# VectorE adds the first expert layer's bias, the second layer runs two blocks behind, slots come through a ring of three groups, and the last batch's routing is spread over more blocks

### What is the reference?

```python
x = x + attention(layernorm(x), Wq, bq, Wk, bk)      # v = k, softmax(q k^T * C**-0.5) v
flat = layernorm(x).reshape(-1, D)                   # 2048 tokens, D = 128
gate = softmax(flat @ w_gate.T)                      # 8 experts
topk_scores, topk_idx = top_k(gate, 2)
h = gelu(einsum('td,edh->teh', flat, W1) + b1)       # erf GELU, hidden size 512
y = einsum('teh,ehd->ted', h, W2) + b2
x = x + sum over the two chosen experts of score * y
```

### Which lines change?

`add_b1` is new on VectorE: it reads `up`'s PSUM tile, adds b1 of the expert (f32, broadcast along the tokens) and writes `hb` in SBUF, a ring of two; GELU reads `hb`. The bias product and its selector tile are gone, b1 comes in by one transposition together with the gate weights, and is kept as four f32 columns behind each expert's packed weights, whose row thus shrinks from 2 x 512 + 128 to 2 x 512 + 8 16-bit elements. LAG is 2. The slot ring holds three groups, and a group is loaded two groups ahead at the first block of a group. The routing of batch 3 goes from steps 0 to 5 to steps 1 to 9, and the additions of batches 0 and 1 are split over four steps.

```diff
-    WB = 2 * F + P
+    WB = 2 * F + 2 * HC
     HR = 3
+    XR = 3
+    NROW = E + E * HC
...
-        xg32 = sb("xg", [P, 8, ROW], F32)
+        xg32 = sb("xg", [P, 4 * XR, ROW], F32)
...
+        hb = w1_flat[:, (HR + 3) * F:(HR + 5) * F].rearrange("p (r h) -> p r h", r=2)
+        b1_all = wpk[:, :, 2 * F:WB].bitcast(F32)
...
-        LAG = 1
+        LAG = 2
...
-            jobs = {0: [("out", b, 3)], 2: [("x2", b)], 3: [("lg", b)], 4: [("rk", b)]}.get(i, [])
+            jobs = {0: [("out", b, 3)], 3: [("x2", b)], 4: [("lg", b)], 6: [("rk", b)]}.get(i, [])
...
-                if gq >= 2:
-                    sp.wait_ge(misc_full, misc_no["xg", gq - 2] + 1)
-                    sp.wait_ge(dest_done, gq - 1)
+                if gq >= XR:
+                    sp.wait_ge(misc_full, misc_no["xg", gq - XR] + 1)
+                    sp.wait_ge(dest_done, gq - XR + 1)
...
                 if v >= RW:
-                    sp.wait_ge(up_full, v - RW + 1)
+                    sp.wait_ge(b1_done, v - RW + 1)
...
-                if v == group_first(gq) + 2 and gq + 2 < NF * NQ:
+                if v == group_first(gq) and gq + 2 < NF * NQ:
                     load_slots(gq + 2)
...
             def gelu(v):
 
-                act.wait_ge(up_full, v + 1)
+                act.wait_ge(b1_done, v + 1)
                 if v >= HR:
                     act.wait_ge(down_done, v - HR + 1)
-                act.activation(hf[:, v % HR, :], UP[v % 2], ACT.Gelu, scale=1.0 / WSCALE).then_inc(gelu_done, 1)
+                act.activation(hf[:, v % HR, :], hb[:, v % 2, :], ACT.Gelu, scale=1.0 / WSCALE).then_inc(gelu_done, 1)
...
-                    if i == 1:
+                    if i == 2:
                         ln_apply(b, 1)
-                    if i == 5:
+                    if i == 6:
                         gate_exp(b)
...
+            def add_b1(v):
+
+                dve.wait_ge(up_full, v + 1)
+                if v >= 2:
+                    dve.wait_ge(gelu_done, v - 1)
+                dve.tensor_tensor(hb[:, v % 2, :].rearrange("p (c n) -> p c n", c=HC),
+                                  UP[v % 2].rearrange("p (c n) -> p c n", c=HC),
+                                  wblk[:, v % RW, 2 * F:WB].bitcast(F32).unsqueeze(2).broadcast_to([P, HC, P]),
+                                  ALU.add).then_inc(b1_done, 1)
...
                 for i in range(steps(b)):
+                    for v in todo[i:i + 1]:
+                        add_b1(v)
                     for job in misc_of_step(b, i):
                         empty_misc(job)
-                    if i == 0:
+                    if i == 1:
                         second_stats(b)
                         ln_aggregate(1)
-                    if i == 3:
+                    if i == 4:
                         top_values(b)
                         top_experts()
+                    if i == 5:
                         name_top(b)
                         choose(b)
-                    if i == 4:
+                    if i == 6:
                         count_new(b)
                         add_up()
+                    if i == 7:
                         open_blocks(b)
                         place_experts(b)
                         place(b)
-                    if i == 5:
+                    if i == 8:
                         compare_ends()
+                        gate_weights(b)
+                    if i == 9:
                         name_blocks(1)
-                        gate_weights(b)
...
-                        if v == group_first(gq) + 3 - (group_len(gq) == 3) and gq + 2 < NF * NQ:
-                            name_rows(gq + 2)
-                    if i == NB + 16:
-                        finish(0)
-                        finish(1)
+                        if v == group_first(gq) + 2 and gq + 1 < NF * NQ:
+                            name_rows(gq + 1)
+                    if NB + 14 <= i < NB + 18:
+                        finish((i - NB - 14) // 2, (i - NB - 14) % 2)
...
                 if v >= 2:
-                    pe.wait_ge(gelu_done, v - 1)
+                    pe.wait_ge(b1_done, v - 1)
                 dst, wb = UP[v % 2], wblk[:, v % RW, :]
-                pe.matmul(dst, wb[:, 2 * F:WB], sel[:, :, :].rearrange("p c n -> p (c n)"), start=True, stop=False)
```

More of the change, by code:

```diff
@@ L62, in preln_attention_moe @@
         ones = sb("ones", [P, P], F16)
-        sel = sb("sel", [P, HC, P], F16)
         two = sb("two", [P, P], F16)
@@ L75, in preln_attention_moe @@
         wblk_flat = wblk[:, :, :].rearrange("p r w -> p (r w)")
-        bst = wblk_flat[0:36, 0:4 * E * P].bitcast(F32).rearrange("p (n e h) -> p n e h", n=2, e=E)
-        bst16 = wblk_flat[0:36, 4 * E * P:6 * E * P].rearrange("p (n e h) -> p n e h", n=2, e=E)
+        bst = wblk_flat[0:33, 0:2 * E * P].bitcast(F32).rearrange("p (e h) -> p e h", e=E)
+        bst16 = wblk_flat[0:33, 2 * E * P:3 * E * P].rearrange("p (e h) -> p e h", e=E)
         xt = sb("xt", [P, 3, T, C], F32)
@@ L147, in preln_attention_moe @@
         dest_i = grid_i[:, 480:480 + T]
-        rows = grid_i[0:E, 512:512 + P].bitcast(F32)
+        rows = grid_i[0:NROW, 512:512 + P].bitcast(F32)
         w1_flat = w1[:, :, :].rearrange("p e h -> p (e h)")
@@ L216, in preln_attention_moe @@
         scat = sem("scat")
-        xg_in = [sem("xg_in0"), sem("xg_in1")]
+        xg_in = [sem(f"xg_in{r}") for r in range(XR)]
         dest_done = sem("dest_done")
@@ L220, in preln_attention_moe @@
         up_full = sem("up_full")
+        b1_done = sem("b1_done")
         gelu_done = sem("gelu_done")
@@ L335, in _ @@
             sp.dma_start(w1[:, :, :], W1.rearrange("e d h -> d e h")).then_inc(s_wf[0], 16)
-            sp.dma_start(rows[:, :], w_gate).then_inc(s_rows, 16)
+            sp.dma_start(rows[0:E, :], w_gate).then_inc(s_rows, 16)
+            sp.dma_start(rows[E:NROW, :], b1.rearrange("e (c h) -> (e c) h", h=P)).then_inc(s_rows, 16)
             for b in (1, 2):
@@ L359, in load_slots @@
                 sp.wait_ge(scat, 16 * 8 * 2 * (f + 1))
-                if gq >= 2:
-                    sp.wait_ge(misc_full, misc_no["xg", gq - 2] + 1)
-                    sp.wait_ge(dest_done, gq - 1)
+                if gq >= XR:
+                    sp.wait_ge(misc_full, misc_no["xg", gq - XR] + 1)
+                    sp.wait_ge(dest_done, gq - XR + 1)
                 js = slice(4 * q, 4 * q + group_len(gq))
-                sp.dma_start(xg[:, 4 * (gq % 2):4 * (gq % 2) + group_len(gq), :],
-                             xs[f].rearrange("(j p) c -> p j c", p=P)[:, js, :]).then_inc(xg_in[gq % 2], 16)
+                sp.dma_start(xg[:, 4 * (gq % XR):4 * (gq % XR) + group_len(gq), :],
+                             xs[f].rearrange("(j p) c -> p j c", p=P)[:, js, :]).then_inc(xg_in[gq % XR], 16)
             def fetch_weights(v):
@@ L371, in fetch_weights @@
                     sp.wait_ge(s_wl, E)
-                    sp.wait_ge(s_bl, 2)
+                    sp.wait_ge(s_bl, 1)
                     sp.wait_ge(s_bh, 2)
@@ L376, in fetch_weights @@
                 if v >= RW:
-                    sp.wait_ge(up_full, v - RW + 1)
+                    sp.wait_ge(b1_done, v - RW + 1)
                 e = sp.value_load(exp_i[0:1, f, j:j + 1], min_val=0, max_val=E - 1)
-                sp.dma_start(wblk[:, v % RW, :], wpk[:, bass.ds(e, 1), :].rearrange("p a w -> p (a w)")).then_inc(w_in[v % RW], 16)
+                sp.dma_start(wblk[:, v % RW, :].bitcast(U32),
+                             wpk[:, bass.ds(e, 1), :].bitcast(U32).rearrange("p a w -> p (a w)")).then_inc(w_in[v % RW], 16)
             def load_results(b):
@@ L396, in _ @@
             for r0 in (0, 32):
-                sp.dma_start(bst[r0:r0 + HC, 0, :, :], b1.rearrange("e (c h) -> c e h", h=P)).then_inc(s_bst, 16)
-                sp.dma_start(bst[r0:r0 + 1, 1, :, :], b2.unsqueeze(0)).then_inc(s_bst, 16)
+                sp.dma_start(bst[r0:r0 + 1, :, :], b2.unsqueeze(0)).then_inc(s_bst, 16)
             sp.wait_ge(s_zero, 1)
@@ L474, in _ @@
             pool.iota(blk_i[:, :, :], pattern=[[1, NB], [0, E]], base=0, channel_multiplier=0).then_inc(s_grid, 1)
-            pool.memset(wpk[:, :, 2 * F:WB], 0.0).then_inc(s_wz, 1)
             pool.memset(b2p[:, :, :], 0.0).then_inc(s_wz, 1)
@@ L479, in _ @@
             pool.memset(tri[:, :], 1.0)
-            pool.memset(sel[:, :, :], 0.0)
             link(pool.memset(two[:, :], 0.0))
@@ L484, in _ @@
             for r0 in (0, 32):
-                pool.affine_select(out=sel[:, :, :], in_=sel[:, :, :], compare_op=ALU.not_equal, fill=1.0,
-                                   base=-r0, pattern=[[-1, HC], [0, P]], channel_multiplier=1)
                 link(pool.affine_select(out=two[:, :], in_=two[:, :], compare_op=ALU.not_equal, fill=1.0 / WSCALE,
@@ L506, in rest_bias @@
             def rest_bias():
-                pool.wait_ge(s_b16, 2)
+                pool.wait_ge(s_b16, 1)
                 pool.wait_ge(s_wl, E)
```

(84 more changed lines are left out.)

### What does the profiler show before the change?

One profiled execution on the slowest core, in us unless ns is written; L12 is line 12 of the kernel. 1 busy time (PEld: TensorE's weight loads), 2 busy tenths in 40 slices (PEclk: granted clock), 3 DMA queues, 4 the chain that ended last, 5 costly groups with the idle time before them and its releaser, 6 DMA issues.

```text
span 400.1 us, 7419 instructions
## 1 busy us (share of the span) xinstructions
PE 338.6 (85%) x2522; PEld 176.3 (44%) x2522; DVE 231.2 (58%) x619; ACT 247.6 (62%) x342; POOL 143.0 (36%) x159
## 2 busy tenths in 40 slices
PE   6777888899978989989989899999889997999900
PEld 2511333323323333323323233235779986998900
DVE  5497788677867987877789987853150000001304
ACT  1407779989878975659875768688464543444400
POOL 4994213211027017013006211036237744453450
PEclk9999999999999999999999999999899999999975
DMA  5979001100001101000201420001345754678214
GB/s 144 326 194 214 12 0 29 26 2 0 28 1 27 29 0 55 0 2 0 53 1 40 153 94 2 0 15 70 116 153 195 241 210 143 215 240 295 82 48 155
DMA packets 32863, 36.11 MB, mean 90 GB/s; under 512 B 3090, under 2 KB 23642, under 8 KB 32828
## 3 DMA queue, kind: packets, MB, share of 16 engines
q1 hardware_dynamic: 30332, 30.49, 25.9%
q0 software_dynamic: 2496, 5.15, 3.9%
HBM read 10.71 MB, written 9.25 MB: 50 GB/s over the span
## 4 chain that ended last, share of the span: by engine, by line
PE 48%; DVE 24%; ACT 9%; issue 7%; DMA 6%; POOL 3%; SPq 1%; POOLq 0%; DVEq 0%; ACTq 0%
DVE q_aug L862 13%; PE AV L1246 10%; PE SM L1199 9%; PE ST L1319 8%; PE ST L1234 6%; DMA xg<-xs 3%; ACT probs L760 2%; DVE q_aug L869 2%; PE ST L1298 2%; PE ST L1303 2%; PE ST L1301 2%; PE ST L1302 2%; DVE stats L816 2%; ACT xn L636 2%; POOL xs L529 2%
## 5 line engine op out<-in xcount | busy, mean ns | idle before, releaser
L862 DVE TENSOR_REDUCE q_aug<-SM 128x1 f16<-128x512 f32 x240 | 153.4, 688 | 46.2 <-PE SM L1199 45.2
L760 ACT ACTIVATE probs<-ST 128x1024 f32<-128x1024 f32 x128 | 125.5, 1022 | 37.3 <-PE ST L1234 36.9
L1199 PE MATMUL SM<-kTm,qT 128*128 128x512 f16 x240 | 84.0, 388 | 15.2 <-DVE q_aug L862 10.0
L1234 PE MATMUL ST<-qT,kTm 128*128 128x512 f16 x256 | 76.2, 383 | 5.0 <-ACT qT L642 4.9
L1246 PE MATMUL AV<-probs,v_aug 128*32 128x512 f32 x512 | 68.2, 605 | 3.1 <-ACT avs L752 2.9
L1199 PEld LDWEIGHTS SM<-kTm,qT 128*128 128x128 f16 x240 | 19.8, 97 | 96.0 <-DVE q_aug L862 86.3
L529 POOL DMA_INDIRECT xs<-x2s,pos x32 | 31.6, 986 | 79.5 <-DVE pos L975 70.9
L539 POOL DMA_INDIRECT yt<-w,dest x46 | 44.8, 973 | 37.5 <-ACT w L673 25.9
L665 ACT ACTIVATE w<-ST 128x512 f32<-128x512 f32 x46 | 27.3, 596 | 48.0 <-PE ST L1303 45.4
L1319 PE MATMUL ST<-w 128*128 x368 | 51.9, 285 | 1.3 <-ACT w L665 1.3
L1319 PEld LDWEIGHTS ST<-w 128*128 128x128 f32 x368 | 45.6, 195 | 1.6 <-issue 1.5
(11 more groups left out here) (174 smaller groups left out, 389.8 us busy)
## 6 DMA issues: line engine op xcount, KB each, us to landing
wblk<-wpk SPq DMA_DIRECT2D x46, 288.0 KB, 2.7
xg<-xs SPq DMA_DIRECT2D x10, 260.0 KB, 3.4
xs<-xg SPq DMA_DIRECT2D x4, 520.0 KB, 8.8
w<-L_ffn_W SPq DMA_DIRECT2D x1, 2048.0 KB, 11.3
kTm<-kT SPq DMA_DIRECT2D x32, 64.0 KB, 2.0
probs<-yt SPq DMA_DIRECT2D x4, 512.0 KB, 4.3
xt<-L_attn_x SPq DMA_DIRECT2D x4, 256.0 KB, 6.9
out<-x SPq DMA_DIRECT2D x4, 256.0 KB, 2.3
```

The source lines that it names most:

```text
L760: act.activation(probs[:, n % 4, :, :], ST[:, n % 2, :, :], ACT.Exp, scale=SCALE).then_inc(exp_done, 1)
L862: dve.tensor_reduce(q_aug[:, b % 2, m % 4, m // 4, 24:25], SM[m % 2][:, :], AX.X, ALU.max, negate=True).then_inc(sm_max, 1)
L1199: pe.matmul(SM[m % 2][:, :], qT0[:, b % 2, h // 4, P * (m % 4):P * (m % 4) + P], kTm[:, b % 2, h // 4, h % 4, :], start=True, stop=True).t ...
L1234: mm = pe.matmul(ST[:, n % 2, k % 2, :], kTm[:, b % 2, g, k, P * c:P * c + P], qT1[:, g % 2, :], start=True, stop=True)
```

### How fast was the old version?

| what | value |
|---|---|
| median of the runs | 401.19 us |
| the profiled execution, its span | 400.1 us |
| TensorE (PE) busy | 338.6 us, 85% |
| ScalarE (ACT) busy | 247.6 us, 62% |
| VectorE (DVE) busy | 231.2 us, 58% |
| GpSimd (POOL) busy | 143.0 us, 36% |
| TensorE in 299.7 to 319.1 us | busy 19.4 of 19.4 us |
| TensorE in 319.1 to 336.4 us | busy 14.6 of 17.3 us |
| TensorE in 360.4 to 377.6 us | busy 16.4 of 17.2 us |

### Faster or slower?

The edit saved 4.0% of the run time.

| | before | changed |
|---|---|---|
| median, same chip | 400.46 us (4 runs) | 383.98 us (4 runs, 383.0 to 385.9) |
| ratio, 95% interval | 1 | 0.9595 (0.9543 to 0.9648) |
| the profiled execution, its span | 400.1 us | 382.9 us |
| stage of the experts, first `up` to the end | 124.1 us | 108.9 us |

A forecast was written before the change was run, and what follows sets the result against it. TensorE sets the expert stage's pace; products 9.8, slot waits 3.3 and routing 3.5 us make 16.6 us, less about 1.2 and 1 us: net 14.4 us, plus 0.3 us in attention, gives 386.5 us (8 in 10: 382.5 to 391.5 us).

The forecast's parts named there:

- The product's time in full: Expert stage: the bias product leaves TensorE in all 46 blocks, 45 x 0.22 = 9.8 us gained.
- Waits for slots: Later expert stage: earlier slot group loads remove TensorE's waits of 2.7 us and some 0.8 us; counted as 3.3 us.
- for routing: First 23.7 us of the expert stage, 3.4 us idle, clock 0.93: spreading the last batch's routing gives back about 3.5 us.
- Terms taken as independent: Expert stage: product 9.8 us, slot waits 3.3 us and routing 3.5 us simply added to 16.6 us.
- The way to the other side: VectorE's in-order adds behind slot waits and routing: 2.4 us in each of 12 groups (29 us), 403 us; slower: 0.02.
- Given back at the end: End of the kernel: last result groups leave later relative to TensorE's end, about 1.2 us lost.
- Result ring: GpSimd starts sending about when it does now, so the ring of three result groups may hold ScalarE once, about 1 us.
- Attention: Attention stage: three fewer ScalarE operations, about 0.3 us gained.

### Why was the prediction right?

The forecast was 386.5 us, with 382.5 to 391.5 us for eight in ten. The change took the kernel from 400.5 to 384.0 us, ratio 0.9595 (0.9543 to 0.9648). The gain was 16.5 us where the forecast had 14.7 us. Its mechanism held: TensorE sets the expert stage and the bias product's time comes back. What it lacked is how much its terms hang on each other.

**The main cause** is that 46 bias products of 0.21 to 0.22 us left TensorE, which sets the expert stage, together with a schedule under which no other chain is longer than TensorE's shortened work. The schedule means three things here: the second layer runs two blocks behind the first (the lag), the slots, which are the token rows of a group of blocks, come through a ring of three groups and are loaded earlier, and the last batch's routing is spread over more blocks. Neither part is enough. Four kernels show it, each as a ratio to the kernel before:

| | old schedule | new schedule |
|---|---|---|
| bias product on TensorE | 1 | 0.9792 (0.9747 to 0.9838), 392.8 us |
| bias added by VectorE | 1.0104 (1.0038 to 1.017), 404.7 us | 0.9595 (0.9543 to 0.9648), 384.0 us |

The move of the bias is worth 8.8 us under the new schedule (392.8 to 384.0 us; 7.9 us by the ratios), and under the old one it costs 3.3 us. The schedule is worth 8.6 us without the move and 20.7 us with it (404.7 to 384.0 us). Separate effects of +1.0% and -2.1% sum to -1.1%, and the kernel got -4.05%. Part of what the move gives does not come from the products: the stage of the experts starts at 273.7 to 274.2 us in five profiled kernels with the moved bias (275.6 us in a sixth) and at 276.0 and 276.6 us in the two without. The split of the additions of batches 0 and 1 also goes with the lower row of the table; behind the copy of the second to last result group the kernel before, the one with the schedule alone and the changed one all take 22.5 to 22.6 us, so it gave nothing there.

**The product's time in full (9.8 us): right.** With a product of the same shape put back at the head of every block, and all else as changed, the kernel took 393.7 us, 9.7 us more (8.7 us by the ratios). The distance from block to block went from 1.67 to 1.89 us.

**Waits for slots (3.3 us) and for routing (3.5 us): the sum right, the account too simple.** The schedule alone gave 8.6 us (6.5 to 10.2 us) where these two terms had 6.8 us (the two waits for slots that the forecast read, 2.7 and 0.8 us, sum to 3.5 us and not 3.3 us). In the traces the TensorE gaps of 2.7 and 0.8 us in the later stretches are gone, and the first stretch, up to the fourth slot group, went from 26.5 us to 20.6 us with the schedule alone (one second layer of 0.95 us leaves that stretch with the second block of lag, and comes back at the end). 2.6 us of this is idle time, and 2.3 us go with the clock, granted at 0.94 before and 1.00 after.

**Terms taken as independent: wrong in principle, though not in the sum.** The forecast priced the schedule by the waits it removed from the old trace. But taken out of the changed kernel one at a time, the lag cost 4.2 us, the slot ring with its early load 16.5 us and the spread routing 10.8 us (3.5, 15.1 and 8.5 us by the ratios). That is 31.5 us in all, where all three taken out together cost 20.7 us: they overlap with each other too. The forecast had 3.3 us for the ring, 3.5 us for the routing and no term for the lag. Its total came near because no part was left out, and that is in part luck: without the ring or without the spread routing the same sum would have given 389.8 and 390.0 us, and these kernels took 400.5 and 394.8 us. The three keep out waits that the move of the bias would have made:
- The old slot load hangs in a loop: transposition of a slot group, a second and a first layer, the addition (0.70 us), SyncE's wait and weight fetch, the load (3.23 us), the next transposition. With the old ring in the changed kernel one turn of this loop took 7.73 us, and eight groups took 8.5 us each; TensorE had 7.1 us of work for a group. Before, TensorE had 8.0 us, and the loop closed in 7.4 to 7.7 us save at slow loads. So a shorter block gains nothing once the loop is the longer one. The addition also lengthens the loop, since SyncE refills a weight buffer only after it: from the transposition to the start of the load it took 4.37 us, and 4.06 us before.
- The old routing put all counting and placing into one step of VectorE, with the next addition behind it. With the old steps in the changed kernel TensorE stood 2.8 us for additions and 3.2 instead of 1.0 us for the second layernorm, and the stretch up to the fourth slot group took 29.0 us instead of 20.6 us.

**The way to the other side (403 us): the time was near by luck, the mechanism partly.** The forecast named VectorE's queue order, with additions behind the wait for slots and behind the routing, as what could turn the gain into 403 us. Its working does not come out: 2.4 us in each of 12 groups are 29 us, which would give 415 us from 386.5 us; 403 us need 1.4 us a group. With the new schedule no such wait came. With the old schedule the kernel did take 404.7 us. The half about routing was right. The other half lies not in VectorE's wait for slots, of which that trace has none, but in SyncE's queue, where the slot load stands behind a weight fetch that waits for an addition: TensorE waited 4.7 us for slots there, in seven waits.

**Given back at the end (1.2 us): about right.** Counted from TensorE's last product, as the forecast did, ScalarE copies the second to last result group 1.6 us later than before. From the last slot group's transposition to the copy of the second to last result group the changed kernel takes 10.2 us, against 8.7 us. From there to the end both take 22.5 us. 0.95 us of the 1.5 us are the second layer that the lag moved here from the first stretch, so they are no loss of the whole.

**Result ring (1 us): did not come.** GpSimd did send from 305.9 us on without a pause until 340 us, but TensorE never waited for it, and ScalarE stood 0.5 us once. That the second block of lag covered it was not shown.

**Attention (0.3 us): too small.** The stage of the experts starts 2.0 us earlier. 0.9 us of that is one operation of ScalarE that no longer stands in one slot of batch 1. The kernel before at that place, by order of time:

```profile
115.93 1.64 ACT L636 ACTIVATE xn<-x,shift,rstd 128x128 f32<-128x128 f32 x4
117.47 1.04 ACT L728 ACTIVATE b2p<-wblk 1x1024 f16<-1x1024 f32 x1
...
118.89 1.90 ACT L760 ACTIVATE probs<-ST 128x1024 f32<-128x1024 f32 x2
```

The changed kernel:

```profile
115.18 1.64 ACT L635 ACTIVATE xn<-x,shift,rstd 128x128 f32<-128x128 f32 x4
...
117.20 1.93 ACT L753 ACTIVATE probs<-ST 128x1024 f32<-128x1024 f32 x2
```

The lead grows here from 0.75 us (115.93 to 115.18) to 1.69 us (118.89 to 117.20), because ScalarE had no idle time in this slot. Nearly all of the 0.75 us are there at 30 us already (ScalarE's first copy of a query tile starts at 29.50 instead of 30.23 us); whether that belongs to the change was not tried. The rest of the 2.0 us was not traced.

### What carries over to other kernels?

Price a change to the bottleneck engine together with the next longest loop: write down the loops through DMA, queues and other engines that close once per group, and compare each with the engine's work per group after the change, not before. Here 8.0 us of work hid a loop of 7.4 to 7.7 us, and 7.1 us did not. When work moves to an idle engine, look at what stands before it in that engine's queue and at who takes its end as a signal: the 0.69 us of the addition were covered, but the order of the routing around them was worth 8 to 11 us. A schedule change that removes 3.3 us of visible waits, as the slot ring did, can be worth four to five times that on a faster kernel, so test parts by taking them out of the new kernel as well as by adding them to the old one.

### What did the runs show of the hardware?

A wait of TensorE can cost more than its length. In the first stretch of the expert stage the granted clock was 0.94 with 3.4 us of idle time (kernel before), 0.88 with 7.2 us (old routing steps) and 0.83 with 7.1 us (bias alone on VectorE). It was 1.00 with 0.8 and 2.1 us (schedule alone, changed kernel). Each mean below 1 mixes spans at 1.2 and at 2.4 GHz. In the kernel with the old routing steps one block's second layer, 0.95 us elsewhere, is shown at half speed:

```profile
283.95 1.81 PE ST L1322 x8
...
301.99 1.81 PE ST L1322 x8
```

Both stand behind waits, of 3.2 and of 2.6 us. The engine did not start slow behind the wait of 2.6 us; its products lengthened within 0.4 us of restarting:

```profile
300.69 0.22 PE L1304 MATMUL ST<-xgT,wblk 128*128 128x128 f16 x1 [2.64 <-DVE w L1007]
...
301.04 0.31 PE L1304 MATMUL ST<-xgT,wblk 128*128 128x128 f16 x1
```

The Trainium skill, "TensorE: Matmul & The Clock Gate", section "HAM oscillation — how this bites in real kernels", describes TensorE falling back to the slow clock in waits for data and starting the next piece of work cold. These rows agree that slow work follows such a wait, but here the next piece began at full speed and slowed after it had begun.

The sum of the waits does not fix the clock. With only the old slot ring put back into the changed kernel, the same stretch had the same routing, 1.8 us of idle time and TensorE's longest wait at 1.1 us (changed kernel 2.1 us and 1.0 us). Yet its granted clock was 0.92 against 1.00, with 0.50 from 282 to 284 us, and the same 223 products kept TensorE busy for 19.9 instead of 18.5 us. So about 1.4 us of such a stretch can come or stay away between two kernels that do nearly the same there.

A forecast from idle time alone misses this part. The one here read the clock of 0.93 in the old trace, but gave the routing 3.5 us, about the idle time alone; the schedule gave 8.6 us (6.5 to 10.2 us) for 6.8 us forecast, too near to prove the point by the total.
